# Two self attentions of a decoder: paired sums of exponentials, maxima ahead of the heads, an output projection moved into the next batch

**Trace summary.** One profiled execution on the slowest core, in us unless ns is written; L12 is line 12 of the kernel. 1 busy time (PEld: TensorE's weight loads), 2 busy tenths in 40 slices (PEclk: granted clock), 3 DMA queues, 4 the chain that ended last, 5 costly groups with the idle time before them and its releaser, 6 DMA issues.

```text
span 1839.2 us, 27993 instructions
## 1 busy us (share of the span) xinstructions
PE 1554.5 (85%) x9286; PEld 602.0 (33%) x9287; DVE 1125.8 (61%) x1676; ACT 879.6 (48%) x1056; POOL 473.6 (26%) x415
## 2 busy tenths in 40 slices
PE   1898999998949983688689999999979999999938
PEld 1323323233216661334332323333222333323213
DVE  4664756656644555899556464646545676767675
ACT  1353362443523332788646454454645455564734
POOL 0523415115130004422241212213133131414120
PEclk9999999999979996799989999999989999999969
DMA  3710201103032446200030110202222020203002
GB/s 103 258 28 23 69 0 52 40 2 89 0 125 98 142 139 130 48 1 1 1 107 21 25 45 0 69 0 69 91 75 63 24 68 23 68 0 91 0 29 92
DMA packets 80848, 106.15 MB, mean 58 GB/s; under 512 B 14112, under 2 KB 51360, under 8 KB 80672
## 3 DMA queue, kind: packets, MB, share of 16 engines
q1 hardware_dynamic: 77216, 97.14, 17.8%
q0 software_dynamic: 3584, 8.39, 2.2%
HBM read 49.26 MB, written 18.35 MB: 37 GB/s over the span
## 4 chain that ended last, share of the span: by engine, by line
PE 55%; issue 13%; DVE 10%; ACT 7%; POOL 2%; SPq 1%; DMA 1%; POOLq 1%; DVEq 0%; ACTq 0%
PE ps L416 26%; PE ps L735 14%; PE ps L824 6%; PE ps L683 3%; ACT arena L931 2%; PE ps L707 1%; DVE arena L1143 1%; SPq L642 1%; PE ps L1912 1%; DVE xn L188 1%; PE ps L1591 1%; DVE arena L1745 1%; PE ps L756 1%; POOLq L147 1%; ACT arena L1640 1%
## 5 line engine op out<-in xcount | busy, mean ns | idle before, releaser
L931 ACT ACTIVATE arena<-ps 128x1024 f32<-128x1024 f32 x384 | 372.0, 1024 | 174.0 <-PE ps L824 173.5
L735 PE MATMUL ps<-arena 128*32 128x512 f32 x3072 | 389.3, 612 | 33.2 <-DVE arena L1012 24.5
L975 DVE TENSOR_REDUCE arena<-ps 128x2 f32<-128x1024 f32 x256 | 306.3, 1220 | 152.1 <-PE ps L683 151.9
L416 PE MATMUL ps<-xt,w 128*128 128x512 f16 (+1 forms) x1872 | 297.6, 311 | 21.4 <-DVEq L147 9.7
L824 PE MATMUL ps<-arena 97*128 97x512 f16 (+1 forms) x768 | 208.9, 384 | 8.7 <-ACT arena L931 6.0
L416 PEld LDWEIGHTS ps<-xt,w 128*128 128x128 f16 (+1 forms) x1872 | 154.3, 100 | 158.6 <-issue 50.8
L416 PE MATMUL ps<-w,arena 128*128 128x512 f16 (+1 forms) x804 | 178.7, 379 | 12.6 <-issue 12.6
L1255 POOL TENSOR_TENSOR arena<-arena 128x512 f16<-128x512 f32 x96 | 115.8, 1209 | 224.0 <-ACT arena L917 188.7
L913 ACT ACTIVATE arena<-ps,arena 128x512 f32<-128x512 f32 x96 | 65.7, 686 | 208.0 <-PE ps L416 170.3
L1143 DVE TENSOR_SCALAR arena<-arena 128x1024 f32<-128x1024 f32 x128 | 106.6, 838 | 65.9 <-ACT arena L931 65.1
L735 PEld LDWEIGHTS ps<-arena 128*32 128x32 f32 x3072 | 76.9, 110 | 208.0 <-issue 180.0
(11 more groups left out here) (195 smaller groups left out, 1854.9 us busy)
## 6 DMA issues: line engine op xcount, KB each, us to landing
arena<-arena SPq DMA_DIRECT2D x576, 64.0 KB, 2.0
raw<-in_ctxT SPq DMA_DIRECT2D x8, 1024.0 KB, 5.4
raw<-in_ffn_parts SPq DMA_DIRECT2D x16, 512.0 KB, 3.5
sorted_x<-arena SPq DMA_DIRECT2D x1, 4864.0 KB, 25.7
arena<-sorted_x SPq DMA_DIRECT2D x19, 256.0 KB, 3.5
sorted_y<-arena SPq DMA_DIRECT2D x19, 256.0 KB, 2.1
out<-x SPq DMA_DIRECT2D x16, 256.0 KB, 2.0
x<-in_x SPq DMA_DIRECT2D x1, 3072.0 KB, 14.3
```

Of the source, the lines that this page charges most:

```text
L416: last = pe.matmul(out, left[l](cl[k]), right[r](cr[k]), start=start and k == 0 and a == 0, stop=stop and k == n - 1 and a == 2)
L735: last = pe.matmul(self.m.ps[HD * j:HD * (j + 1), 7 if ones else 6, :], left, self.pt[:, u % 2, j * S:(j + 1) * S], start=kb == 0, stop=kb ...
L931: act.activation(self.pt[:, u % 2, 2 * h * S:(2 * h + 2) * S], flat(self.m.ps[:, 2 * h:2 * h + 2, :]), ACT.Exp, scale=SOFTMAX_SCALE).then_ ...
L975: v.tensor_reduce(self.mx[:, g % 2, j:j + 2, t:t + 1].rearrange("p h t -> p (h t)"), self.slot_banks(item, b), AX.X, ALU.max).then_inc(sel ...
```

**Old kernel.**

| what | value |
|---|---|
| median of 3 runs | 1841.78 us (1840.26 to 1842.62) |
| the profiled execution's time | 1841.2 us |
| its span | 1839.2 us |
| TensorE (PE) busy | 1554.5 us (85%) |
| VectorE (DVE) busy | 1125.8 us (61%) |
| ScalarE (ACT) busy | 879.6 us (48%) |
| GpSimd (POOL) busy | 473.6 us (26%) |
| share of the chain that ended last | PE 55%, issue 13%, DVE 10%, ACT 7% |

**Computes.**

```python
x = x + _L0_attn_ref(_layernorm(x), ...)      # self attention, rotary
x = x + _L0_xattn_ref(_layernorm(x), ...)     # experts
x = x + _L0_ffn_ref(_layernorm(x), ...)       # quantized MLP
x = x + _L1_attn_ref(_layernorm(x), ...)      # self attention
x = x + _L1_xattn_ref(_layernorm(x), ...)     # cross attention
x = x + _L1_ffn_ref(x, ...)                   # FP8 linear
# a self attention
q, k, v = (split_heads(x @ w.T + b) for w, b in ...)   # the first: q, k = apply_rope(q), apply_rope(k)
probs = softmax(einsum('bhqd,bhkd->bhqk', q, k) * scaling)
out = merge_heads(einsum('bhqk,bhkd->bhqd', probs, v)) @ out_w.T + out_b
```

**Modification.** In the self attentions VectorE adds the exponentials of two key blocks, and TensorE multiplies the added block with ones, once for every two units. A third block of exponentials and the added block lie in the space of the Q/K chunks. All products for the maxima stand ahead of the heads; in a first batch six of them stand in unit 0. The output projection of a batch, which was behind its heads, stands between the Q/K and the value projections of the next batch, and its sum with the input goes over ScalarE and GpSimd; that of the last batch stands alone. VectorE multiplies the contexts with the inverted sums. In the rotary attention the product with the sine moves from VectorE, behind the rotation, to GpSimd, ahead of it, and the final norm of a batch moves into the heads of the next. The diff, cut to its core (the rotary attention has plans of the same kind):

```diff
--- before.py
+++ after.py
...
         self.pt = take(2 * HG * S).rearrange("p (n t) -> p n t", n=2)
...
+        if not cross:
+            chunks = self.qf.rearrange("p w a c t -> p (w a c t)").bitcast(F32)
+            self.pts = [self.pt[:, 0], self.pt[:, 1], chunks[:, 0:HG * S]]
+            self.pair_sum = chunks[:, HG * S:2 * HG * S]
...
-    WITH_PROJ = ('', '', 'pp', 'pp', 'pp', 'p', 'pp', 'pp')
-    WITH_V = ('pp', 'mpp', 'pp', 'mpp')
-    WITH_UNIT = {1: ',p,,p', 2: ',p,,p', 3: ',,p,', 4: 'p,,,p', 5: ',p,,', 6: 'm,p,,p', 7: ',,p,', 8: ',,p,', 9: ',p,,', 11: 'm,,,', 13: ',,,x', 15: ',,,x'}
+    ADDS = NH // 2
+    WITH_PROJ = ("", "", ",pp", ",pp", "p,pp", "p,pp", "m,pp", ",pp")
+    WITH_OUT = (",pp", ",pp", "m,pp", "p,pp")
+    WITH_V = ("p,pp", "m,pp", ",pp", ",pp")
+    WITH_UNIT = {3: "m,,,", 8: ",,,x", 10: ",,,x", 12: ",,,x", 14: ",,,x"}
+    FIRST_PROJ = ("", "", ",pp", ",pp", "p,pp", "p,pp", "m,pp", ",pp")
+    FIRST_V = ("p,pp", "p,pp", "p,mpp", "p,pp")
+    FIRST_UNIT = {0: "m,pp,,pppp", 3: "m,,,", 8: ",,,x", 10: ",,,x", 12: ",,,x", 14: ",,,x"}
...
+    def p(self, u):
+        return self.pt[:, u % 2, :] if self.cross else self.pts[u % 3]
+
+    def pe_sum(self, pe, p, start, stop):
+        for j in range(HG):
+            last = pe.matmul(self.m.ps[HD * j:HD * (j + 1), 7, :], self.ones, p[:, j * S:(j + 1) * S],
+                             start=start, stop=stop, tile_position=(0, HD * j))
+        return last
+
+    def pe_sums(self, pe, u, b):
...
+        elif u < NH and u % T == T - 1:
+            self.pe_pair_sum(pe, u // 2 - 1, b)
+        elif T < u < NH and u % T == 1:
+            self.pe_pair_sum(pe, (u - T) // 2 + 1, b)
+
+    def pe_pair_sum(self, pe, n, b):
+        if n % 2 == 0 and n:
+            pe.wait_ge(*self.at(self.sums_read, b * C + n // 2))
+        pe.wait_ge(*self.at(self.paired, 2 * (b * self.ADDS + n + 1)))
+        self.pe_sum(pe, self.pair_sum, n % 2 == 0, n % 2 == 1).then_inc(self.pair_read, 1)
...
+    def pe_batch(self, pe, b):
+        first = isinstance(b, int)
...
+        for n in range(self.NPROJ):
+            self.pe_proj(pe, n, b)
+            if n == 0 and not first:
+                self.pe_pair_sum(pe, self.ADDS - 1, b - 1)
+            if self.rope and n:
+                self.pe_rotate(pe, n - 1, b)
+            self.pe_planned(pe, b, "proj", n, 1)
...
+        if not first:
+            self.weights.wait(pe, 3)
+            pe.wait_ge(*self.at(self.cl, b * C))
+            for i in range(T):
+                self.wait_free(pe, ("v", i), b)
+                self.pe_out(pe, i, [0, 1])
+                self.pe_planned(pe, b, "out", i, 0)
+                self.pe_out(pe, i, [2, 3]).then_inc(self.out_full, 1)
+                self.pe_planned(pe, b, "out", i, 1)
+        self.pe_project_values(pe, b)
+        self.pe_heads(pe, b)
...
+    def act_wait_block(self, act, u, h, b):
+        before = u - 3
+        if u == 2:
+            for half in range(2):
+                act.wait_ge(*self.at(self.stacked[half], (b + 1) * 24 * 16))
+        if before >= 0:
+            act.wait_ge(*self.at(self.values_done, b * NH + before + 1))
+            act.wait_ge(*self.at(self.paired, 2 * (b * self.ADDS + before // 2) + h + 1))
...
+    def dve_add(self, v, n, b):
...
+        v.wait_ge(*self.at(self.pair_read, b * self.ADDS + n))
+        for h in range(2):
+            cols = slice(2 * h * S, (2 * h + 2) * S)
+            v.wait_ge(*self.at(self.exp_done[h], b * NH + 2 * n + 2))
+            v.tensor_tensor(self.pair_sum[:, cols], self.p(2 * n)[:, cols], self.p(2 * n + 1)[:, cols], ALU.add).then_inc(self.paired, 1)
...
+            if self.rope and not first:
+                if u == 0:
+                    self.dve_final_moments(v, b - 1)
+                if u == 2:
+                    self.dve_final_apply(v, b - 1)
...
     def dve_rotate(self, v, n, b):
...
-        v.tensor_tensor(self.bank(item), self.bank(item), self.sin, ALU.mult).then_inc(self.sin_part, 1)
...
     def pool_self(self, g, b, first):
...
+                g.tensor_tensor(self.qs[:, n % 2, :], self.qb[:, n % 2, :], self.sin, ALU.mult).then_inc(self.qs_ready, 1)
                 g.tensor_tensor(self.t1[:, n % 2, :], self.qb[:, n % 2, :], self.cos, ALU.mult).then_inc(self.t1_ready, 1)
```

More of the change, by code:

```diff
@@ L171, in __init__, with dve_stats, dve_aggregate @@
         self.at = counter(m.start)
+    def dve_stats(self, v, src, tiles):
+        for i in tiles:
+            v.bn_stats(self.m.stats[:, i, :], src(i)).then_inc(self.sums, 1)
     def dve_moments(self, v, b, src):
+        self.dve_stats(v, src, range(T))
+        self.dve_aggregate(v, b)
+    def dve_aggregate(self, v, b):
         m = self.m
-        for i in range(T):
-            v.bn_stats(m.stats[:, i, :], src(i)).then_inc(self.sums, 1)
         v.wait_ge(*self.at(self.sums, b * T + T))
@@ L181, in dve_moments, with dve_apply @@
             v.bn_aggr(m.mv[:, i, :], m.stats[:, i, :]).then_inc(self.moments, 1)
-    def dve_apply(self, v, b, src, dst):
+    def dve_apply(self, v, b, src, dst, tiles=range(T)):
         m = self.m
@@ L418, in three_passes, with in_halves @@
     return last
+def in_halves(pe, out, left, right, between, start=True):
+    half = C // 2
+    three_passes(pe, out, left, right, range(half), range(half), start, False)
+    between()
+    return three_passes(pe, out, left, right, range(half, C), range(half, C), False, True)
 class Attention(Phase):
@@ L490, in __init__ @@
             seq.append(("rot", self.NPROJ - 1))
-        seq += [("v", i) for i in range(T)] + [("out", i) for i in range(T)]
+        seq += [("v", i) for i in range(T)]
+        if cross:
+            seq += [("out", i) for i in range(T)]
         self.place = {it: (n % 4, n // 4) for n, it in enumerate(seq)}
+        if not cross:
+            self.place.update({("out", i): (i, None) for i in range(T)})
         self.uses = len(seq) // 4
@@ L502, in __init__ @@
         self.bank_free = [self.sem(f"bank_free{k}", NB * self.frees[k]) for k in range(4)]
-        self.plan = self.make_plan()
-        n = self.slot_items = [sum(k == s for k, _ in self.slots.values()) for s in range(2)]
+        self.plans = [self.make_plan(True), self.make_plan(False)]
+        self.slot_items = [sum(k == s for k, _ in self.plans[0][1].values()) for s in range(2)]
+        assert self.slot_items == [sum(k == s for k, _ in self.plans[1][1].values()) for s in range(2)]
+        self.of_batch(0)
         self.slot_full, self.slot_free = ([s(f"{name}{k}", self.slot_count(k, NB)) for k in range(2)]
@@ L569, in make_plan @@
         elif self.rope:
-            proj, values, units = self.ROPE_WITH_PROJ, self.ROPE_WITH_V, self.ROPE_WITH_UNIT
-        else:
-            proj, values, units = self.WITH_PROJ, self.WITH_V, self.WITH_UNIT
-        places = [(("proj", n), k) for n, k in enumerate(proj)] + [(("v", i), k) for i, k in enumerate(values)]
+            proj, values, units = (self.ROPE_FIRST_PROJ, self.ROPE_FIRST_V, self.ROPE_FIRST_UNIT) if first else (
+                self.ROPE_WITH_PROJ, self.ROPE_WITH_V, self.ROPE_WITH_UNIT)
+            out = () if first else self.ROPE_WITH_OUT
+        else:
+            proj, values, units = (self.FIRST_PROJ, self.FIRST_V, self.FIRST_UNIT) if first else (
+                self.WITH_PROJ, self.WITH_V, self.WITH_UNIT)
+            out = () if first else self.WITH_OUT
+        places = [((name, n, step), k) for name, table in (("proj", proj), ("out", out), ("v", values))
+                  for n, kinds in enumerate(table) for step, k in enumerate(kinds.split(","))]
         lead = len(places)
@@ L626, in sp @@
         sp.wait_ge(*self.at(self.const, 16 * len(loads)))
[L628 to L646, removed]
+        if self.cross:
+            with sp.Fori(0, NB) as b:
+                self.sp_batch(sp, b)
+        else:
+            self.sp_batch(sp, 0)
+            with sp.Fori(1, NB) as b:
+                self.sp_batch(sp, b)
         if self.cross:
@@ L652, in sp @@
             sp.wait_ge(*self.at(self.slot_free[0], self.slot_count(0, NB)))
+            sp.wait_ge(*self.at(self.sent, NB - 1))
         self.sp_following(sp)
@@ L655, in sp, with sp_batch @@
             self.following.weights.sp_rest(sp)
+    def sp_batch(self, sp, b):
+        m, io = self.m, self.io
+        self.of_batch(b)
+        if self.cross:
+            nb = (b + 1) % NB
+            sp.wait_ge(*self.at(self.audio_low, b + 1))
+            sp.dma_start(m.raw[:, 0],
+                         io["ctxT"][bass.ds(nb * D, D), :].rearrange("(c p) o -> p c o", p=P)).then_inc(self.audio_loaded, 16)
+        for half in range(2):
+            order = ((0, self.kst, (0, 0, 1)), (1, self.qst, (0, 1, 0)))
+            for n, (w, stack, parts) in enumerate(reversed(order) if self.cross else order):
+                sp.wait_ge(*self.at(self.fl, b * self.NPROJ + 4 * half + (2 * (n + 1) if self.cross else n + 3)))
+                for r, part in enumerate(parts):
```

(245 more changed lines are left out.)

363 lines of the change are left out of this document (174 added, 189 removed).

**Predicted.** TensorE was taken to bound both self attentions: 64 us from halved sums plus 13 and 4 us of waits make 81, less 25 given back, net 56 us. Predicted 1786 us, range 1766 to 1814.

**Outcome.** Run time went down by 3.0%.

The changed kernel took 1784.21 us (median of 4 runs, 1782.81 to 1789.3) against 1841.02 us before (median of 4): a ratio of 0.9701, with a 95% interval of 0.9679 to 0.9723. The profiled execution has a span of 1783.6 us, with TensorE busy 1501.2 us, VectorE 1273.1, ScalarE 883.6 and GpSimd 544.8 us.

What follows compares the result with a forecast made beforehand.

Steps and rivals of the forecast that it cites:

- 81 were forecast: Gain in us before give-backs: 64 from halved sums in the self attentions, 13 and 4 from waits in first and second.
- The halved sums: Both self attentions: adding two key blocks first halves TensorE's sums with ones, saving 64 us over eight batches.
- The 7.95 us a batch: Self attentions: half of the 15.9 us per batch that TensorE's sums with ones were taken to cost.
- the 25 us given back: Self attentions: loss for unevenly filled units, GpSimd's extra sine products and final norms in the heads, and crowded first-batch maxima.
- waits at batch borders: Self attentions: TensorE waits that go, 13 us over three borders in the first, an estimated 4 us in the second.
- The waits named: First attention: 1.65 us for transposed sums, VectorE held by a norm; 2.75 us for a rotation behind the final norm.
- TensorE does the same products, only earlier: Self attentions: all 32 maxima of 1221 ns move into the projections, competing with rotations there; TensorE's products stay the same.
- crowded maxima: Each first batch of the self attentions: maxima crowd there, one part of the 25 us given back, without its own size.
- VectorE as the pacemaker: Projections and heads: in-order VectorE makes TensorE wait 10 us more per batch, 80 lost against 64, 1858 us; slower 0.07.
- the forecast's reckoning: Self attentions: 16 additions of 1224 ns add 19.6 us a batch to VectorE, about 76 of about 105 us, under TensorE.

**Why the prediction came out right, and which steps of it missed.**

The forecast was 1786 us, and 1784.21 us was measured. The main cause is the one named: TensorE sets the pace in the self attentions, and half of its sums with ones were taken off it. With those sums alone put back the kernel took 1831.49 us, 44 us more by the ratios. The rest of the forecast's sum is right in total and not term by term. An estimate from the runs and traces below: some 97 us were gained (60 by the sums at their spacing, 26 by the order of the work in later batches, 11 in the cross attention) where 81 were forecast, and some 39 were given back (16 of the sums, 23 in the first batches) where 25 were. That the two errors cancel is luck.

- **The halved sums, forecast at 64 us: 44 us.** The mechanism was right and the size off. The 7.95 us a batch came from busy time that overlaps. In the timelines 16 records of values and sums follow each other in 1.86 us, so 8 records of sums take 0.93 us, or 7.4 us a batch, and 59.5 us over eight batches. With the sums put back, a later batch of the second attention grew by 6.7 to 6.8 us (from 95.2 to 102.0 and 101.9 us), and the first batches by 8.8 and 7.5 us (from 114.8 to 123.5 and from 109.5 to 117.0). Later batches of the first attention grew by only 3.5 to 5.1 us (from 108.8 and 109.0 to 112.3 and 114.1), and the stretches behind each last batch by 3.0 and 3.5 us. There the halved sums wait for VectorE's additions: 8.4 us in all in the first attention, 2.45 of them at its end, where no later work stands in between, and 2.45 us at the end of the second. The kernel with all the sums does not have these waits. Part of the 25 us given back lies here.
- **The order of the work, forecast at 17 us for waits at batch borders: nothing on balance.** The waits named did go. TensorE had waited for transposed sums 6.6 us in the first attention and 6.2 us in the second, and 8.5 us for rotations behind the final norm; of these 0.5 us in the second attention and 2.8 us for rotations, now behind GpSimd's sine product, are left. But with the sums put back, all the reordering and the cross attention together left 11 us (0.6%), and the cross attention alone accounts for 11, each known to some 5 us. In the trace of that kernel the stretches from batch 1 on are 26 us shorter than before, summed over both attentions (in the first, 112.3 and 114.1 us against 119.3 and 119.4). The first batches took 23 us more: 123.5 against 116.9 us, 117.0 against 104.1, and 86.5 against 82.6 us until the first value projection of all. So the step that failed is the price of the first batches.
- **"TensorE does the same products, only earlier" missed what a first batch does.** It has no output projection to hide maxima behind, so more of them stand among its value projections (19.0 us in the second attention, against 13.9 in a later batch) and six pairs of products in unit 0 of its heads, and VectorE has the next batch's norm in its list between them. In the first batch of the first attention TensorE's waits for maxima went from 2.2 to 9.4 us. The changed kernel, timeline of VectorE and TensorE in the second attention:

```profile
952.89 2.47 DVE L175 BATCH_NORM_STATS2 stats<-x 128x6 f32<-128x512 f32 x4
...
955.70 4.58 DVE L1160 TENSOR_REDUCE arena<-ps 128x2 f32<-128x1024 f32 x4
956.95 0.61 PE L745 MATMUL ps<-arena 32*128 32x512 f16 x2 [3.42 <-DVE arena L1160]
...
958.62 1.89 PE L967 MATMUL ps<-arena 97*128 97x512 f16 x4
...
965.24 1.03 PE L967 MATMUL ps<-arena 97*128 97x512 f16 x4
```

and its stretches, with the granted clock third from the end:

```profile
948.00:950.00 2.00, 0.73 (x3) 0.20 (x3) 1.57 (x3) 0.00 (x0) 0.00 (x0) 1.00 0.20 46
950.00:952.00 2.00, 1.55 (x9) 0.32 (x8) 1.49 (x2) 1.76 (x2) 0.00 (x0) 0.63 0.01 2
952.00:957.00 5.00, 1.05 (x6) 0.16 (x4) 4.93 (x12) 1.46 (x2) 1.06 (x2) 0.50 0.00 0
957.00:964.00 7.00, 6.47 (x20) 1.21 (x20) 5.64 (x5) 2.57 (x3) 0.17 (x1) 0.50 0.00 0
964.00:970.00 6.00, 6.00 (x42) 1.45 (x41) 2.09 (x3) 4.55 (x6) 0.00 (x0) 0.98 0.02 3
```

  From 948 to 950 us TensorE was busy 0.73 us of 2, waiting for maxima and their transfer. Then the granted clock fell, to 0.63 and to 0.50, the 1.2 GHz level. It stayed there through the wait of 3.42 us for maxima (busy 1.05 us of 5) and the next 7 us of nearly full work, where four scores take 1.89 instead of 1.03 us. The heads of this batch, from the first scores to the end of the last, took 47.9 us, the later ones 38.7. The forecast named crowded maxima among what it gave back, but had no price for them.
- **The cross attention was not in the forecast at all: 11 us.** The whole diff turns the next batch's tokens by single tiles there too, although it was described as a change to the self attentions. With the cross attention of before put back, the kernel took 1796.67 us. TensorE's wait for the transposed sums of the last group went from 2.64 to 1.68 us, and its next products kept their usual length.
- **VectorE as the pacemaker, the way named to a slower kernel, did not come.** It was busy 79.78 us of 100 in the second attention while TensorE was busy 97.89. In the first it did hold TensorE, for 8.4 us. Contrary to the forecast's reckoning, that was not the length of its list alone: in a kernel that leaves out GpSimd's sums of input and bias in later batches, and so that bias in its output, the time was 1777.12 us (ratio 0.9658, 0.9624 to 0.9691), some 7 us less by the medians, though the interval overlaps that of the changed kernel. TensorE's waits for additions in the first attention were 2.5 us there.

What stays open: the parts of the reordering were never run one by one, and no run moves a first batch's maxima, so their price, and that of the low clock behind them, is read from the traces.

**What to carry to other kernels.**

Where one engine is full, count the work taken off it by the spacing in the timeline, not by busy time that overlaps, and expect all of it only in stretches where the engine that takes over has slack at that moment. Read a diff for every stage that it touches: a fifth of this gain came from a stage that its description left out. A wait ahead of a dense stretch can cost more than its length. In the cross attention a wait of 2.64 us was followed by products at a granted clock of 0.72 and 0.50, and one of 1.68 us by products at 1.00; the first batch of the second attention worked for 7 us at 0.50. So place what a first iteration needs as carefully as the steady state.

**What the hardware showed that was not expected.**

Two VectorE additions with both inputs in SBUF took 2.32 us, and 3.31 us when one GpSimd operation of 1.19 us ran beside them; this is the same batch after batch. The changed kernel, second attention, both engines:

```profile
1069.14 2.32 DVE L1321 TENSOR_TENSOR arena<-arena 128x1024 f32<-128x1024 f32 x2
...
1073.90 1.19 POOL L1414 TENSOR_TENSOR arena<-arena 128x512 f16<-128x512 f32 x1 [11.51 <-ACT arena L1037]
1073.99 3.31 DVE L1321 TENSOR_TENSOR arena<-arena 128x1024 f32<-128x1024 f32 x2
```

The pair is longer by 0.99 us, nearly the whole of the other engine's operation, as if one had stood still for the other. The Trainium skill, page "SBUF — State Buffer", section "Who interferes with whom", says that a VectorE instruction with two SBUF inputs contends with a GpSimd instruction that reads SBUF; section "SBUF: two separate sides" of that page says that whichever of the two starts first holds the shared port pair for its whole instruction and the other blocks. By that rule the trace agrees, with 3.31 against 2.32 us. Two additions that ran beside GpSimd's four sums of input and bias, in the kernel with the last maxima moved ahead of the heads, took 4.50 us and agree too. It goes the other way as well: in the first attention of the changed kernel (254 us) the same GpSimd operation (L1414) started 0.23 us behind an addition and took 2.01 us itself, while the pair took 3.32.
